# Alternating PSUM pairs in the preparation, more throw-away matmuls, and wide probability products in two halves

### Which function is being tuned?

```python
def _L0_attn_ref(x, Wq, Wk, Wv, Wo):
    q = (x @ Wq.T).reshape(B, S, H, Dh)
    k = (x @ Wk.T).reshape(B, S, H, Dh)
    v = (x @ Wv.T).reshape(B, S, H, Dh)
    q, k = _rope(q, k)
    scores = jnp.einsum('bqhd,bkhd->bhqk', q, k) * scale
    scores = jnp.where(causal, -jnp.inf, scores)
    attn = jax.nn.softmax(scores, axis=-1)
    out = jnp.einsum('bhqk,bkhd->bqhd', attn, v).reshape(B, S, H * Dh)
    return out @ Wo.T

def _L0_ffn_ref(x, router_w, w1, b1, w2, b2):
    logits = jnp.einsum('tc,ec->te', x_flat, router_w)
    probs = jax.nn.softmax(logits, axis=-1)
    top_w, top_idx = jax.lax.top_k(probs, K)
    top_w = top_w / (jnp.sum(top_w, axis=-1, keepdims=True) + 1e-09)
    h = jax.nn.relu(jnp.einsum('tc,efc->tef', x_flat, w1) + b1[None])
    y = jnp.einsum('tef,ecf->tec', h, w2) + b2[None]
    sel = jnp.take_along_axis(y, top_idx[:, :, None], axis=1)
    ...

xn = _layernorm(x, axis=-1)
x = x + _L0_attn_ref(xn, ...) + _L0_ffn_ref(xn, ...)
```

### What was edited?

In the preparation every use of PSUM takes the next of the two pairs in turn (`place_of`), and the logits of a sequence are made after v and after the transposes of the next sequence; ScalarE and VectorE take their work in a matching order, and 11 tiles of maxima of unit 0 are made early where there were 9. The transposed gates are copied as soon as they are made, the routing counts go to bank 3, and the first scores wait for the gates' copy (`gT_kept`), the products for the tables (`routed`). There are more throw-away matmuls, in other banks. In the attention the products of a step begin between its heads 1 and 2; the products of the steps that are at least 384 columns wide, but for those with the first keys, are made in two halves, the second behind heads 2 and 3.

```diff
-        PREPARED = {(2, "k"): 1, (2, "ks"): 1, (2, "v"): 1, (3, "logits"): 1, (3, "q"): 1, (3, "qs"): 1, (3, "k"): 1,
-                    (3, "ks"): 1, (3, "v"): 1}
+        PREPARED = {(2, "k"): 1, (2, "ks"): 1, (2, "v"): 1, (2, "logits"): 1, (3, "q"): 1, (3, "qs"): 1, (3, "k"): 1,
+                    (3, "ks"): 1, (3, "v"): 1, (3, "logits"): 2}
+
+        def place_of(b, stage):
+
+            return pair[(7 * b + ("turned", "q", "qs", "k", "ks", "v", None, "logits").index(stage)) % 2
+                        if stage != "turned" else (7 * b - (b > 0)) % 2]
...
-        WARM = [28, 30, 1, 6, 16]
+        WARM = [30, 45, 1, 10, 22, 6]
...
             nc.scalar.activation(table_s[:, 0:1], eps_s[:], ACT.Sqrt).then_inc(s["table_loaded"], 1)
             roots(0)
+            turned(0)
             roots(1)
-            turned(0)
-            keep_logits(0)
-            roots(2)
             act.wait_ge(s["zeros_ready"], 1)
             clear_stack(0)
             for b in range(B):
                 high(b, 0)
+                if b == 0:
+                    roots(2)
                 keep_values(b)
                 if b + 1 < B:
                     turned(b + 1)
+                high(b, 1)
+                keep_logits(b)
                 if b == 0:
                     roots(3)
                     nc.scalar.activation(table_s[:, 1:2], eps_s[:], ACT.Exp).then_inc(s["table_loaded"], 1)
-                high(b, 1)
                 if b + 1 < B:
-                    keep_logits(b + 1)
                     clear_stack(b + 1)
...
             cos_q(0)
+            sin_q(0)
             row_stats(2)
-            sin_q(0)
+            cos_k(0)
+            sin_k(0)
             normalise(2)
-            cos_k(0)
             row_stats(3)
-            sin_k(0)
             for b in range(1, B):
-                early_items(b, "logits")
                 cos_q(b)
...
                 early_items(b, "v")
+                early_items(b, "logits")
...
             v.tensor_tensor(gates[:], gates[:], m1, ALU.add).then_inc(s["chosen_ready"], 1)
+            dve.wait_ge(s["logits_made"], B)
+            dve.wait_ge(s["gT_made"], 1)
+            v.tensor_copy(gT.rearrange("p a b -> p (a b)"), bank[:, 2, 0:2 * P]).then_inc(s["gT_kept"], 1)
...
-            dve.wait_ge(s["gT_made"], 1)
-            v.tensor_copy(gT.rearrange("p a b -> p (a b)"), bank[:, 1, 0:2 * P]).then_inc(s["routed"], 1)
+            dve.sem_inc(s["routed"], 1)
...
             def sequence(b):
                 pe.wait_ge(s["xnT_ready"], b + 1)
-                for t in range(T):
-                    last = mm(pair[0][:, t * E:(t + 1) * E], xnTs[b % 2][:, t * P:(t + 1) * P], w_router[:],
-                              start=True, stop=True)
-                last.then_inc(s["logits_made"], 1)
-                early_items(b, "logits")
+                project_rows(b, 0, "q", "q_made")
+                early_items(b, "q")
                 if b:
-                    pe.wait_ge(s["v_copied"], b)
-                project_rows(b, 0, 1, "q_made")
-                early_items(b, "q")
-                pe.wait_ge(s["logits_copied"], b + 1)
-                project_rows(b, 1, 0, "qs_made")
+                    pe.wait_ge(s["logits_copied"], b)
+                project_rows(b, 1, "qs", "qs_made")
                 early_items(b, "qs")
                 pe.wait_ge(s["q_used"], b + 1)
-                project_rows(b, 2, 1, "k_made")
+                project_rows(b, 2, "k", "k_made")
...
                 if b + 1 < B:
                     turn_rows(b + 1)
+                pe.wait_ge(s["v_copied"], b + 1)
+                for t in range(T):
+                    last = mm(place_of(b, "logits")[:, t * E:(t + 1) * E], xnTs[b % 2][:, t * P:(t + 1) * P],
+                              w_router[:], start=True, stop=True)
+                last.then_inc(s["logits_made"], 1)
+                early_items(b, "logits")
...
-            def products(u, r, n):
+            def first_products(u, r, n):
...
                 pe.wait_ge(s["probs_made"], u * (NS * HG) + (n + 1) * HG)
                 if kb >= 4 * c:
                     pe.wait_ge(s["diag_masked"], u * 8 + c * 4 + (kb - 4 * c) + 1)
+                last = products(r, n, q0, middle(n))
+                if not in_two(n):
+                    last.then_inc(s["probs_used"], 1)
+
+            def second_products(r, n):
+                if in_two(n):
+                    products(r, n, middle(n), HALF).then_inc(s["probs_used"], 1)
+
+            def in_two(n):
+
+                c, kb, q0 = STEPS[n]
+                return kb > 0 and q0 <= P
+
+            def middle(n):
+                q0 = STEPS[n][2]
+                return (q0 + HALF) // 2 if in_two(n) else HALF
+
+            def products(r, n, begin, end):
+                c, kb, _ = STEPS[n]
                 for h in range(HG):
-                    last = mm(pv[32 * h:32 * h + 32, q0:HALF], vst[r % 2][:, kb, h, :], probs[n % 3][:, h, q0:HALF],
+                    last = mm(pv[32 * h:32 * h + 32, begin:end], vst[r % 2][:, kb, h, :], probs[n % 3][:, h, begin:end],
                               start=kb == 0, stop=kb == 4 * c + 3)
-                last.then_inc(s["probs_used"], 1)
+                return last
...
                         if h % 2 and todo:
                             score_item(*todo.pop(0))
+                        if h == 1:
+                            first_products(u, r, j)
                     for item in todo:
                         score_item(*item)
                     if j == TURN and more(u, 1):
                         turn_max(u + 1, (r + 1) % 4)
-                    products(u, r, j)
+                    second_products(r, j)
...
             turn_rows(0)
+            keep_warm(WARM[5], 7)
             for b in range(B):
                 sequence(b)
-            pe.wait_ge(s["v_copied"], B)
-            keep_warm(WARM[1], 3)
+            pe.wait_ge(s["logits_copied"], B)
+            keep_warm(WARM[1], 0)
             count_tokens()
...
             pe.wait_ge(mrow_stored[0], mrow_count(0, 0))
-            pe.wait_ge(s["routed"], 1)
+            pe.wait_ge(s["gT_kept"], 1)
             for n in range(LEAD):
                 for h in range(HG):
                     score(0, 0, n, h)
+            pe.wait_ge(s["routed"], 1)
             all_units(pe, unit, None, experts)
```

More of the change, by code:

```diff
@@ L243, in block_program @@
         q_first k_first q_split k_split stack_cleared zeros_stored masks_loaded v_made v_copied logits_made logits_copied """
-        names += """rt_step rt_shifted rt_exped chosen_ready counted gT_made routed
+        names += """rt_step rt_shifted rt_exped chosen_ready counted gT_made gT_kept routed
         zeros_ready slots_zeroed scattered """
@@ L671, in turned @@
                 if b >= 2:
-                    act.wait_ge(s["v_made"], b - 1)
-                nc.scalar.copy(xnTs[b % 2], pair[0]).then_inc(s["xnT_ready"], 1)
+                    act.wait_ge(s["logits_made"], b - 1)
+                nc.scalar.copy(xnTs[b % 2], place_of(b, "turned")).then_inc(s["xnT_ready"], 1)
             def keep_logits(b):
@@ L677, in keep_logits @@
                 nc.scalar.copy(logits[:, b * T:(b + 1) * T, :],
-                               pair[0][:, 0:T * E].rearrange("p (t e) -> p t e", e=E)).then_inc(s["logits_copied"], 1)
+                               place_of(b, "logits")[:, 0:T * E].rearrange("p (t e) -> p t e", e=E)
+                               ).then_inc(s["logits_copied"], 1)
             def keep_values(b):
@@ L682, in keep_values @@
                 nc.scalar.copy(v_all[:, b * G:(b + 1) * G, :, :].rearrange("p g t e -> p t g e"),
-                               pair[1].rearrange("p (t g e) -> p t g e", t=T, g=G)).then_inc(s["v_copied"], 1)
+                               place_of(b, "v").rearrange("p (t g e) -> p t g e", t=T, g=G)).then_inc(s["v_copied"], 1)
             def high(b, n):
@@ L820, in cos_q @@
             def cos_q(b):
-                cosine(b, "q_made", "q_used", pair[1], turned_q, 1)
+                cosine(b, "q_made", "q_used", place_of(b, "q"), turned_q, 1)
             def sin_q(b):
-                sine(b, "qs_made", "qs_used", parts_written[0], pair[0], rope_q)
+                sine(b, "qs_made", "qs_used", parts_written[0], place_of(b, "qs"), rope_q)
             def cos_k(b):
-                cosine(b, "k_made", "k_used", pair[1], turned_k, 2)
+                cosine(b, "k_made", "k_used", place_of(b, "k"), turned_k, 2)
             def sin_k(b):
-                sine(b, "ks_made", "ks_used", parts_written[1], pair[0], rope_k)
+                sine(b, "ks_made", "ks_used", parts_written[1], place_of(b, "ks"), rope_k)
             def read_item(u, r, n):
@@ L1050, in _ @@
             et = "p (e t) -> p e t"
-            earlier = bank[:, 0, 0:NT * E].rearrange("p (t e) -> p t e", e=E)
-            inblock = bank[:, 0, NT * E:2 * NT * E].rearrange("p (t e) -> p e t", e=E)
```

(46 more changed lines are left out.)

### What did one profiled run look like?

The page is one execution under the profiler, slowest core; times in us unless marked ns, Lnnn a source line. Parts: engine busy times, 40 slices in busy tenths (PEclk is TensorE's granted clock), DMA queues, the critical chain, the costliest instruction groups (busy, mean ns, idle before and its releaser), DMA issues.

```text
span 796.9 us, 17463 instructions
## 1 busy us (share of the span) xinstructions
PE 722.6 (91%) x5745; PEld 422.7 (53%) x5745; DVE 575.8 (72%) x977; ACT 450.5 (57%) x1090; POOL 255.3 (32%) x306
## 2 busy tenths in 40 slices
PE   7688977899999999999999999799999998989887
PEld 4455423444444444444444444599999973444344
DVE  4643687877877977977977977466666658999434
ACT  1434302557757756756766766566766646657541
POOL 2345510242443332332332332000000017666731
PEclk8768967999999999999999999899999999999799
DMA  8179954014526514413404403232222254211734
GB/s 212 28 159 225 234 186 55 20 35 82 105 68 108 112 51 81 76 32 56 76 17 71 76 26 63 57 97 69 66 69 66 69 127 73 52 39 48 177 90 129
DMA packets 64617, 69.31 MB, mean 87 GB/s; under 512 B 9934, under 2 KB 52430, under 8 KB 64490
## 3 DMA queue, kind: packets, MB, share of 16 engines
q1 hardware_dynamic: 60458, 60.08, 34.2%
q0 software_dynamic: 4096, 8.40, 4.2%
HBM read 41.11 MB, written 26.67 MB: 85 GB/s over the span
## 4 chain that ended last, share of the span: by engine, by line
PE 68%; DVE 14%; ACT 11%; issue 3%; DMA 3%; SPq 1%; POOL 0%; ACTq 0%; DVEq 0%; POOLq 0%
PE bank L1215 16%; PE bank L1230 15%; ACT probs L731 10%; PE bank L1272 9%; PE bank L1290 8%; DVE mx L839 6%; PE bank L1191 6%; PE bank L1126 3%; PE bank L1198 3%; PE bank L1141 1%; DVE xn_all L985 1%; DMA k_high<-slots_out_d,slot 1%; PE bank L1281 1%; PE bank L1114 1%; PE bank L1160 1%
## 5 line engine op out<-in xcount | busy, mean ns | idle before, releaser
L731 ACT ACTIVATE probs<-bank 128x512 f32<-128x512 f32 (+3 forms) x768 | 319.4, 494 | 221.8 <-PE bank L1215 219.4
L839 DVE TENSOR_REDUCE mx<-bank 128x2 f32<-128x1024 f32 (+3 forms) x320 | 348.3, 1115 | 75.4 <-PE bank L1198 64.2
L1215 PE MATMUL bank<-stack 64*128 64x512 f32 (+3 forms) x768 | 238.8, 433 | 37.2 <-ACT probs L731 27.8
L1215 PEld LDWEIGHTS bank<-stack 64*128 64x128 f32 x768 | 107.7, 187 | 216.5 <-ACT probs L731 156.7
L632 POOL TENSOR_SCALAR_AFFINE_SELECT probs<-probs 128x512 f32<-128x512 f32 x128 | 81.8, 640 | 437.8 <-ACT probs L731 437.6
L1191 PE MATMUL bank<-stack 64*128 64x512 f32 (+3 forms) x768 | 177.7, 390 | 1.5 <-DVE mx L839 1.4
L1230 PE MATMUL bank<-probs,vst 128*32 128x512 f32 (+3 forms) x1536 | 167.6, 509 | 1.1 <-POOL probs L632 1.0
L1191 PEld LDWEIGHTS bank<-stack 64*128 64x128 f32 x768 | 90.9, 191 | 13.4 <-DVE mx L839 8.1
L1272 PE MATMUL bank<-tiles_s,staged 128*128 128x128 f32 x576 | 79.7, 282 | 0.7 <-ACT tiles_s L736 0.7
L1290 PE MATMUL bank<-staged,q_high 128*128 128x128 f32 x576 | 76.7, 276 | 0.5 <-DVE k_high L1018 0.5
L1198 PE MATMUL bank<-masks_b 64*128 64x128 bf16 (+1 forms) x1024 | 77.1, 211 | 0.0
(11 more groups left out here) (131 smaller groups left out, 475.1 us busy)
## 6 DMA issues: line engine op xcount, KB each, us to landing
stack<-parts_d SPq DMA_DIRECT2D x96, 128.0 KB
slots_in_d<-const_s SPq DMA_DIRECT2D x4, 1152.0 KB, 10.5
tiles_s<-slots_in_d SPq DMA_DIRECT2D x72, 64.0 KB, 1.8
slots_out_d<-k_high SPq DMA_DIRECT2D x72, 64.0 KB, 1.6
early<-in_w_experts SPq DMA_DIRECT2D x8, 514.0 KB
stack<-parts_d SPq DMA_DIRECT2D x64, 64.0 KB
parts_d<-probs SPq DMA_DIRECT2D x8, 512.0 KB, 6.1
heads_d<-xnT SPq DMA_DIRECT2D x124, 18.0 KB
```

The lines of the kernel that those rows point to most:

```text
L731: nc.scalar.activation(probs[n % 3][:, h, q0:HALF], st_of(at)[:, 0:HALF - q0], ACT.Exp, scale=SCALE).then_inc(s["probs_made"], 1)
L839: v.tensor_reduce(to, src.rearrange("p g (a k) -> p g a k", k=w), AX_X, ALU.max, negate=True).then_inc(s["scores_read"], 1)
L1215: mm(st_of(at)[:, 0:HALF - q0], kstk[r][g][:, hp, kb * P:(kb + 1) * P], qstk[r][g][:, hp, c * HALF + q0:(c + 1) * HALF], start=True, stop=True
```

### What were the times without the change?

| what | value |
|---|---|
| time, median of 3 runs (lowest to highest) | 796.76 us (793.59 to 798.33) |
| profiled execution, its time / its span | 798.68 us / 796.9 us |
| granted TensorE clock, mean of the span | 0.942 |
| busy PE / DVE / ACT / POOL | 722.6 / 575.8 / 450.5 / 255.3 us |
| chain that ended last, by engine | PE 68%, DVE 14%, ACT 11%, issue 3%, DMA 3% |
| chain, costliest lines | PE L1215 16%, PE L1230 15%, ACT L731 10%, PE L1272 9%, PE L1290 8%, DVE L839 6%, PE L1191 6% |
| first attention score (L1215) begins | 134.60 us |

### What did the forecast say?

The prediction took the chain of waits, through the preparation up to the first score and the 16 attention units, as the bound. Gains of 10 us in the preparation and about 8 us in the attention gave 779 us, range 762 to 797 us.

### Did it help?

The kernel now needs 3.2% less time.

The changed kernel took 771.32 us (median of four runs, 768.93 to 773.38) against 797.27 us for the kernel before: a ratio of 0.9675, 95% interval 0.9652 to 0.9698, so 3.2% faster. Of a kernel's executions, those over 1.5% longer than its fastest are left out of the ratios given here, but not out of the medians. The profiled execution took 773.38 us, with a span of 771.6 us and a mean granted clock of 0.958 (before 0.942).

What follows compares the result with a forecast made beforehand.

Steps and rivals of the forecast that it cites:

- 27.8 us of idle time: Attention: TensorE stands idle 27.8 us over the whole kernel before L1215, waiting for ScalarE's exponentials; halves should feed ScalarE more evenly.
- a price of 13.4 us: Attention: a product in two halves takes 0.14 us more; 96 splits over 16 units cost 13.4 us.
- the 8 us of the attention: All 16 attention units: if the idle time and some hidden waiting go, about 8 us stay as gain.
- for four sequences I take 8 us off: Preparation: logits moved behind the next sequence's transposes fill a wait, and normalise(2) leaves cos_k(0)'s way: 8 us off.
- The first score's wait for the routing tables: End of preparation: first scores waited 4.11 us for the tables; now only the products wait for these, about 3 us gained.
- The maxima made early: Preparation: two more early maxima gain a little; gates' copy and extra throw-away matmuls ahead of turn_max lose as much.
- the waiting hidden in the modelled matmul times: Attention: some waiting counted within TensorE's matmul times goes along with the idle time, part of the 8 us gain.
- The forecast's way to the other side: Attention: TensorE-bound, idle moves to products awaiting VectorE's heads copy, 13.4 us paid, preparation keeps 3 us: 807 us; slower 0.14.

### Why was the prediction right, and which of its terms were not?

**The side and the range were right, the sum was not.** Forecast were 779 us and a gain of 18 us, 10 in the preparation and 8 in the attention, in a range from 762 to 797 us. Measured were 771.32 us, a gain of 26 us; in the profiles the preparation gave 27.7 us, and the attention, with the last units, lost 2.5 us. Two errors of opposite sign met, and that the time lies well inside the range is partly luck. The forecast's own terms don't quite give its sums either: 8 us for the four sequences and 3 us for the tables, with the rest cancelling, are 11 and not 10; and 27.8 us of idle time less a price of 13.4 us leave 14.4 us, so the 8 us of the attention was a choice.

**The main cause is the order of the preparation.** The first score starts at 106.95 us instead of 134.6 us, and with the attention put back to its old form the kernel still took 776.39 us instead of 796.96 us. With the logits put back before q the changed kernel took 781.32 us and its first score came 7.9 us later; with VectorE's old order it took 776.45 us, and the first score came 4.3 us later. Each is one piece undone alone, so the two need not add up, and more than half of the gain is in neither. Part of the rest is seen to begin with ScalarE. In the kernel before it took the roots of the second sequence's layer norm before it copied the first turned rows; TensorE waited 3.13 us for that copy, ran the logits behind it at half clock (3.58 us instead of 1.95 us), and began the first q at 17.88 us. In the changed kernel the copy comes first, and q begins at 12.49 us. In every run that kept this order the first sequence ran at a clock of 1.00, also with the logits back before q, or of 0.91 with VectorE's old order; what it is worth by itself was not tried.

**The step that failed: "for four sequences I take 8 us off".** The four sequences came out 18.2 us shorter, and with the routing behind them 19.1 us (the counting of the tokens started at 87.18 us instead of 106.25 us). The forecast added up waits and durations of the logits, and 8 us is about what went in waits: TensorE's idle time in the four sequences fell by 8.4 us, from 14.8 to 6.4 us. What it left out is the clock: TensorE's busy time fell as well, by 9.8 us, from 69.7 to 59.9 us, although six throw-away matmuls and two tiles of maxima came in. The first two sequences had run at a granted clock of 0.75 and 0.65; with the waits gone they ran at 1.00 and 0.83, and the first alone went from 25.05 to 12.70 us, part of that because its logits moved behind it. The forecast's own rows showed the two levels: the same sixteen logit matmuls took 3.58 us in the second sequence and 1.95 us in the fourth of the kernel before. That the clock came with the order and not with the added throw-away matmuls is shown by the run with their old numbers: 773.38 us, first score at 106.98 us, first sequence at a clock of 1.00.

**The first score's wait for the routing tables: right.** About 3 us were forecast from its wait of 4.11 us. It now starts 6.2 us behind the transposes of the row maxima instead of 9.0 us, 2.8 us less.

**The maxima made early: a term put at nothing.** The forecast let the extra throw-away matmuls and the gates' copy cancel the gain of the two maxima tiles made early. But the matmuls cancel among themselves: 15 more hold up the counting by 1.3 us and give that back at the full clock behind it. So the gain stayed: nine tiles instead of eleven are left behind the counting, and they took 9.2 us from the first one to the closing throw-away matmuls instead of 13.9 us (10.6 us with the old numbers of throw-away matmuls).

**The halves up to the experts: right in size, only partly in mechanism.** A unit of the attention went from 29.93 us to 29.47 us from one copy of the heads to the next, 0.46 us where 0.5 us were forecast (8 us over 16 units), and from the first score to the experts the kernel saved 5.5 us. The price of one split was read rightly: two products of 256 columns take 1.14 us instead of 1.00 us. But the idle time that was to pay for it went only in part. Over the whole kernel the waits of the scores for ScalarE fell from 27.8 to 18.3 us, and the busy time of the products rose by 26.3 us instead of 13.4 us (15.6 us of it before the experts). What paid was the waiting hidden in the modelled matmul times, which the forecast named in passing: the busy time of the scores fell from 238.8 to 210.5 us. The products' line in part 5 of the page before (busy after: 193.9 us):

```profile
L1230 PE MATMUL bank<-probs,vst 128*32 128x512 f32 (+3 forms) x1536 | 167.6, 509 | 1.1 <-POOL probs L632 1.0
```

**The last four units: not as forecast.** The forecast took the gain for all 16 units alike. In the last four VectorE also sums the experts' results, and there the profile of the changed kernel is 8.0 us longer, at a granted clock of 0.85 where it had been 0.93. With whole products in these units alone that stretch took 144.6 us instead of 153.7 us in the profile, but the kernel 768.91 us, a difference of 2.4 us within the scatter. So a loss there is likely and its size is not shown; 8 us is that of the longest of four executions. The forecast's way to the other side, TensorE waiting for VectorE's copy of the heads, was no large thing: 1.9 us over the whole kernel.

**What stays open** is what the halves are worth over the whole kernel. Two comparisons say about 5 us: with whole products the changed kernel took 776.39 us (0.976 of the kernel before, with halves 0.968), and the halves alone in the kernel before came out at 0.993. But the spans of the two profiles with and without them are 771.6 and 771.1 us, and the halves alone took from 790.34 to 810.62 us.

### What carries over to other kernels?

In a stretch where TensorE waits often, read its granted clock before adding up durations: a wait that goes may bring the full clock with it, and then the other matmuls of the stretch get shorter too, not only the one that waited. Put work that nobody waits for (here the logits) where TensorE would wait for a copy, and let VectorE make what TensorE waits for before it makes anything for later. A rearrangement that pays in the steady units may lose where another engine carries more work: cut the span into stages and judge each by itself.

### What did the runs show of the hardware?

VectorE's normalising of one sequence, eight instructions, took 2.14 us while GpSimd was idle, and 8.46 us while GpSimd made three additions and subtractions of 128x1024. Timeline of VectorE and GpSimd in the kernel after:

```profile
13.34 2.14 DVE L808 TENSOR_SCALAR xn_all<-early,staged 128x128 f32<-128x128 f32 x8
...
22.36 8.46 DVE L808 TENSOR_SCALAR xn_all<-early,staged 128x128 f32<-128x128 f32 x8
22.36 2.36 POOL L577 TENSOR_TENSOR early<-early 128x1024 f32<-128x1024 f32 x1 [2.11 <-DVE early L824]
...
24.80 2.35 POOL L582 TENSOR_TENSOR early<-early,q_high 128x1024 fp32r<-128x1024 f32 x1
...
27.10 2.35 POOL L582 TENSOR_TENSOR early<-early,k_high 128x1024 fp32r<-128x1024 f32 x1
```

The three take 7.06 us, and 8.46 less 2.14 is 6.32 us, so by the difference VectorE's instructions stood still for most of that time, although VectorE counts as busy. The Trainium skill says of this, in "SBUF — State Buffer", section "Terms", that the two engines share one pair of ports, which one of them holds for a whole instruction while the other is fully blocked; the trace agrees with its 8.46 us. Here it cost time on the path: behind it and the row statistics of the fourth sequence (2.2 us), the second sequence's first product with cos starts only at 32.96 us, and TensorE waits 2.73 us for it.

The scatter is worth knowing too. The kernel before stayed within 4.7 us in its first four runs and within 1.5 us in each of two sets of seven, while the six kernels of the experiments spread over 3.9 to 20 us in four or five runs; in one kernel the mean granted clock of a run went from 0.978 at 763.38 us to 0.962 at 771.03 us.
